# Moving the read of the output projection from VectorE to ScalarE in a two-layer gated attention kernel

## The diff under test

ScalarE reads the projection from PSUM in both layers, after the exponential of the same slot; it scales by gamma in layer 0 and only copies in layer 1. GpSimd adds layer 1's bias in SBUF, ahead of its two other operations. Layer 0's last two items go into ScalarE's queue at place 3 of layer 1's gate pass.

```diff
-                if sparse and k == 0 and n == 0:
-                    late(act)
+                if sparse and k == 0:
+                    late(act, n)
...
         gate_in, new = flat(pair_of(g_in, i)), flat(pair_of(x_old, i))
+        if biased:
+            biased_s = s_scaled[:, i % 2].rearrange("p (j d) -> p j d", d=D)
+            bias = small[:, S_PB:S_PB + D].unsqueeze(1).broadcast_to([P, 2, D])
+            nc.gpsimd.tensor_tensor(biased_s, biased_s, bias, ALU.add).then_inc(bias_added, 1)
+            pool.wait_ge(bias_added, no + 1)
         nc.gpsimd.tensor_tensor(gate_in, s_scaled[:, i % 2], gate_in, ALU.mult).then_inc(gated, 1)
...
-    def late_scalar(act):
-        high_attention(act, B - 1, 1, 1)
+    def scale_out(act, b, i):
+        act.wait_ge(small_full, small_count(("o", i), b))
+        after(act, gated, b * 4 + i - 1)
+        scale = 1.0 if biased else gammas[:, 5:6]
+        nc.scalar.activation(s_scaled[:, i % 2], small_at_bank(("o", i), b), ACT.Copy, scale=scale).then_inc(s_done, 1)
+
+    def late_scalar(act, n):
+        if n == 0:
+            high_attention(act, B - 1, 1, 1)
+        if n == 3:
+            for _, i in BEHIND:
+                scale_out(act, B - 1, i)
...
                     exponential(b, g, n)
+                    if here and here[0][0] == "o":
+                        scale_out(act, here[1], here[0][1])
...
-    def scale_out(dve, b, i):
-        dve.wait_ge(small_full, small_count(("o", i), b))
-        after(dve, gated, b * 4 + i - 1)
-        out, ps_small = s_scaled[:, i % 2], small_at_bank(("o", i), b)
-        if biased:
-            bias = small[:, S_PB:S_PB + D]
-            for j in range(2):
-                ins = nc.vector.tensor_tensor(out[:, j * D:(j + 1) * D], ps_small[:, j * D:(j + 1) * D],
-                                              bias, ALU.add)
-            ins.then_inc(s_done, 1)
-        else:
-            nc.vector.tensor_scalar(out, ps_small, gammas[:, 5:6], None, ALU.mult).then_inc(s_done, 1)
-
     def late_vector(dve):
-        for _, i in BEHIND:
-            scale_out(dve, B - 1, i)
+        pass
...
                 for n in range(SLOTS):
-                    here = small_at(b, g, n)
-                    if here and here[0][0] == "o":
-                        scale_out(dve, here[1], here[0][1])
...
-            heads_1.late_scalar(act)
+            for n in (0, 3):
+                heads_1.late_scalar(act, n)
```

More of the change, by code:

```diff
@@ L1078, in attention_pass @@
     out_stored = [sem("out_stored_even"), sem("out_stored_odd")]
+    if biased:
+        bias_added = sem("bias_added")
     s_done, gated, x_added = sem("s_done"), sem("gated"), sem("x_added")
```

## What the kernel has to compute

```python
xn = _layernorm(x)
s = _L0_attn_ref(xn, wq, wk, wv, wo)      # ternary weights, ends in matmul(out, w_eff.T) * gamma
g = _silu(_L0_ffn_ref(xn, w1, w2, w3))
x = x + s * g
xn = _layernorm(x)
s = _L1_attn_ref(xn, ...)                 # ends in out @ W_proj + b_proj
g = _silu(_L1_ffn_ref(xn, ...))
x = x + s * g
```

## Baseline

| | |
|---|---|
| median of 3 runs | 1630.99 us (1627.9 to 1635.42) |
| profiled execution | 1639.16 us, span 1637.4 us, granted clock 0.968 |
| PE / DVE / ACT / POOL busy | 1497.8 / 1260.2 / 939.9 / 481.7 us |
| chain that ended last, by engine | PE 77%; DVE 12%; DMA 3%; issue 3%; ACT 2%; POOL 1% |
| 1200 to 1600 us (attention of layer 1), busy of 400 us | PE 393.77, DVE 341.57, ACT 282.87, POOL 152.56 |
| ScalarE, PSUM tile of 128x512 (L533) | 594 ns each |
| VectorE, layer 0's scaled read of 128x512 (L1407) | 751 ns each, 16 times |

### One profiled run, no edit

How to read it: one execution, slowest core, us unless ns; L and a number is a source line. 1 busy time by engine, 2 the same in 40 slices (tenths; PEclk the granted TensorE clock), 3 DMA queues, 4 the chain that set the end, 5 groups by cost and what they waited for, 6 DMA issues and landing times.

```text
span 1637.4 us, 52097 instructions
## 1 busy us (share of the span) xinstructions
PE 1497.8 (91%) x22426; PEld 973.3 (59%) x22426; DVE 1260.2 (77%) x1923; ACT 939.9 (57%) x1354; POOL 481.7 (29%) x647
## 2 busy tenths in 40 slices
PE   4999998999999999878999999795799999999996
PEld 3877774555555555446888888674455545555543
DVE  7665746898988897727888888677589888898871
ACT  4654453776776776763344444321377677676674
POOL 1454441235334343431000000000133433433434
PEclk9999998999999999998999999888799999999999
DMA  3468712424516434023122221405543352452401
GB/s 112 134 156 186 184 66 67 109 69 103 127 43 146 84 83 150 3 66 110 33 79 78 78 79 66 82 23 125 80 103 76 90 131 51 110 119 48 115 4 52
DMA packets 119974, 148.21 MB, mean 91 GB/s; under 512 B 10721, under 2 KB 92769, under 8 KB 119393
## 3 DMA queue, kind: packets, MB, share of 16 engines
q1 hardware_dynamic: 119744, 144.88, 35.0%
HBM read 93.19 MB, written 50.86 MB: 88 GB/s over the span
## 4 chain that ended last, share of the span: by engine, by line
PE 77%; DVE 12%; DMA 3%; issue 3%; ACT 2%; SPq 1%; POOL 1%; POOLq 0%; DVEq 0%; ACTq 0%
PE ps L1486 15%; PE ps L1528 14%; PE ps L1550 14%; PE ps L807 12%; PE ps L844 9%; DVE max_in L1378 5%; PE ps L818 4%; PE ps L1490 3%; PE ps L1464 3%; PE ps L829 2%; ACT a_probs L1350 1%; DMA a_stack<-in_ones 1%; PE ps L1454 1%; SPq L1146 1%; PE ps L776 1%
## 5 line engine op out<-in xcount | busy, mean ns | idle before, releaser
L1378 DVE TENSOR_REDUCE max_in<-ps 128x2 f32<-128x1024 f32 (+3 forms) x768 | 703.4, 948 | 154.9 <-PE ps L1486 90.8
L1350 ACT ACTIVATE a_probs<-ps 128x1024 f32<-128x1024 f32 (+3 forms) x768 | 599.4, 809 | 274.1 <-PE ps L1528 271.4
L1486 PE MATMUL ps<-a_stack 96*32 96x512 bf16 (+5 forms) x5736 | 427.0, 331 | 48.3 <-DVE max_in L1378 17.6
L1528 PE MATMUL ps<-a_stack 99*32 99x512 bf16 (+3 forms) x6144 | 391.5, 331 | 9.5 <-DMA a_stack<-maxT 3.7
L1550 PE MATMUL ps<-a_probs,a_v 128*17 128x512 f32 (+3 forms) x3072 | 322.7, 493 | 3.1 <-DVE a_turned L1418 1.0
L1486 PEld LDWEIGHTS ps<-a_stack 96*32 96x32 bf16 (+1 forms) x5736 | 164.7, 97 | 252.0 <-issue 93.9
L807 PE MATMUL ps<-f_xT,f_up 128*128 128x512 f32 (+1 forms) x1152 | 294.5, 407 | 12.8 <-DVE f_xT L637 4.4
L1283 POOL TENSOR_SCALAR_AFFINE_SELECT a_probs<-a_probs 128x512 f32<-128x512 f32 x256 | 165.7, 647 | 383.9 <-ACT a_probs L1350 383.9
L807 PEld LDWEIGHTS ps<-f_xT,f_up 128*128 128x128 f32 (+1 forms) x1152 | 216.7, 192 | 69.2 <-DVE f_hid L656 7.3
L1490 PE MATMUL ps<-causal,ident_b 128*32 128x128 bf16 (+1 forms) x3820 | 219.2, 222 | 0.0
L1528 PEld LDWEIGHTS ps<-a_stack 99*32 99x32 bf16 x6144 | 136.3, 97 | 122.5 <-DVE max_in L1378 35.2
(11 more groups left out here) (99 smaller groups left out, 1317.9 us busy)
## 6 DMA issues: line engine op xcount, KB each, us to landing
a_stack<-qk_parts SPq DMA_DIRECT2D x384, 128.0 KB
qk_parts<-f_parts SPq DMA_DIRECT2D x32, 768.0 KB, 5.9
values<-f_v_out SPq DMA_DIRECT2D x16, 544.0 KB, 4.3
a_v<-values SPq DMA_DIRECT2D x64, 136.0 KB, 2.5
gate<-f_g_out SPq DMA_DIRECT2D x16, 512.0 KB, 3.0
a_g_in<-gate SPq DMA_DIRECT2D x32, 256.0 KB, 3.8
f_x_in<-in_x SPq DMA_DIRECT2D x8, 512.0 KB, 4.5
a_x_old<-in_x SPq DMA_DIRECT2D x16, 256.0 KB, 2.9
```

The source lines that it names most:

```text
L1350: nc.scalar.activation(probs[:, at:at + 2, 0:w], pair_at(("E", no), w), ACT.Exp).then_inc(exp_done, 1)
L1378: nc.vector.tensor_reduce(max_in[:, gn % 2, piece, 2 * p:2 * p + 2, i], pair_at(("M", no), w), AX.X, ALU.max).then_inc(max_taken, 1)
L1486: ins = nc.tensor.matmul(out[c:c + strip], q_stack[g][0:PRODUCTS, head, i * P + c:i * P + c + strip], k_stack[g][0:PRODUCTS, head, piece * ...
L1528: ins = nc.tensor.matmul(out[c:c + VW], k_stack[g][0:PRODUCTS + MAXROWS, head, j * P + c:j * P + c + VW], q_stack[g][0:PRODUCTS + MAXROWS, ...
```

## A guess before measuring

TensorE was taken to bound the kernel where the change acts (busy 393.77 of 400 us). The terms 4.5 + 1 + 1 + 1.7 + 0.7 + 2.6 - 4 gave 7.5 us slower; with some slack, 1637 us, range 1626 to 1647 us.

## Timing with the edit

The kernel now needs 0.92% more time.

The kernel takes 1644.88 us (median of 6 runs) against 1629.85 us (6 runs of the kernel before). The ratio is 1.0092, with a 95% interval of 1.0073 to 1.011: about 15 us slower, between 12 and 18. Two executions, one of the kernel before and one of the kernel with the read put ahead, took about 2147 us at a granted clock of 0.652 and enter no ratio. TensorE has the same work as before, VectorE has 23 us less, ScalarE 17 us and GpSimd 21 us more.

The account below looks back on a forecast made before the run.

Parts of the forecast that it names:

- the outcome that was given the largest chance: Whole kernel: time within 0.5% of before, chance 0.46; faster by over 0.5% had 0.14, slower by over 0.5% had 0.40.
- Layer 0, 1 us forecast: Batch ends in layer 0, with two GpSimd operations: TensorE waits a few tenths for the mask, three times, 1 us.
- fit into its idle time: ScalarE: its 32 added reads of about 0.6 us each fit into its idle time; no cost was counted.
- 4.5 + 1 = 5.5 us forecast: Layer 1: late mask stalls TensorE 1.5 us at three batch ends; other in-loop items add 1 us in all.
- 1.7 + 0.7 + 2.6 = 5.0 us forecast: Last group 1.7 us, before the last transposes 0.7, very end 2.6 for six GpSimd operations instead of four.
- VectorE's relief: Both layers: VectorE loses about 25 us of reads, from which TensorE was credited 2 us per layer.

## Review

### Why the prediction had the direction right and the size wrong

The main cause of the 15 us (1630 to 1645 us, ratio 1.0092) is the place of the read in ScalarE's queue. It stands behind the exponential of its slot, and that exponential needs scores that TensorE only makes after the projection. So the read starts 1.6 us after those scores begin (372.73 and 374.32 in layer 0), TensorE waits one slot later for the part of PSUM (the bank) that the projection still holds, and GpSimd starts late. With the read put ahead of the exponential and nothing else altered, the kernel was only 0.18% slower than before (interval -0.07% to +0.43%), and the stretches with projections took 147.73 us in layer 0 and 182.31 us in layer 1, against 153.48 and 189.46 us with the change and 147.70 and 182.14 us before.

The 1644.88 us lie within the stated 1626 to 1647 us, but the outcome that was given the largest chance, a time within 0.5% of before, did not come. Point by point, with what the forecast of 7.5 us more (given as 1637 us after some slack) had said:

- **Layer 0, 1 us forecast, 5.8 us measured.** This step failed. It priced only the mask that GpSimd does late, and left out the PSUM bank. No wait for a mask shows in layer 0's loop; waits for the read make 4.5 of the 5.8 us. At one boundary TensorE waited 1.36 us for the read that ended at 375.00, and went on at 375.14. A second run shows that it is the bank and not ScalarE's extra work: with VectorE doing the reads as before but behind a maximum, TensorE waited 2.08 us at that place and the kernel became 2.1% slower.
- **ScalarE's 32 reads "fit into its idle time".** In amount they do: with the reads ahead of the exponentials and the bias left out, both layers took the time of before. But ScalarE's idle time lies ahead of the exponential, while it waits for scores (1.11 us ahead of the one at 373.40), and the read was put behind it. The Trainium skill, page "PSUM — Partial Sum Buffer", section "Engine vs sequencer instructions", says that the queues of ScalarE, VectorE and GpSimd are strictly first in, first out. The trace agrees: with its projection done at 372.80, the read began only at 374.32, behind the exponential that had begun at 373.40.
- **Layer 1, 4.5 + 1 = 5.5 us forecast for GpSimd's third operation, 7.3 us measured.** The mechanism was there, and nearly to the time: counted from the transposition of row maxima before it, the mask was forecast to end after 15.67 us and ended after 15.64 us. It held TensorE up for 1.06 us where I had forecast 1.5, as TensorE came to it about 0.5 us later than before. But with the addition left out 3.8 us stayed, the wait for the bank again, so the masks make 3.5 us of the 7.3. That 5.5 is near 7.3 is in part luck: the masks were put too high and the bank at nothing. And with the read placed early, the addition costs nothing in the layers: the mask ended at 1268.20, 0.04 us ahead of its use.
- **The end, 1.7 + 0.7 + 2.6 = 5.0 us forecast, 4.7 us measured.** The sum held, its first two parts did not. Counted from the last transposition of row maxima, VectorE's last transposition but one began 0.8 us later than before (1.7 forecast), its last one a further 1.4 us later (0.7 forecast), and the end came a further 2.5 us later (2.6 forecast). With the read placed early 3.0 us of the 4.7 stay, and with the addition left out none, so GpSimd's operation is the larger part there.
- **VectorE's relief, 2 us credited per layer, none measured.** With both causes of loss removed (the read early, the addition left out), the stretches of the two layers took 147.73 and 182.11 us, against 147.70 and 182.14 us before, though VectorE had some 23 us less to do. In layer 1 TensorE waited 2.0 us for VectorE's maxima, in 7 waits of at most 0.3 us, and still 2.0 us in 7 waits with the reads gone from VectorE: the reads had not caused them.

The terms came to 7.5 us, the measured parts to 17.8. Of the 10.3 us between, 4.8 are layer 0, 4.0 the relief that did not come and 1.8 layer 1, less 0.3 at the end.

### What to carry to other kernels

When an instruction that frees a buffer moves to another engine, look first at what stands ahead of it in that engine's queue, and when the buffer's next user wants it; the busy time of the engines does not show this. Here one exchange of two neighbouring instructions was worth 12 of 15 us (1.0092 against 1.0018). The Trainium skill, page "Perfetto Trace Analysis", section "Matmuls", says to let independent matmul groups rotate through PSUM banks so that emptying one overlaps the next group's matmuls; this kernel rotates, and its trace adds that the rotation only hides a read that ends before the bank comes round, here one to three slots later (TensorE waited 1.36 us where it did not).

### What was not expected

- Spans also differ outside the stretches that the change touches. The stretch of layer 0 that is left out above took 28.83 us in the kernel with the read put ahead, and 33.36 us in the one that also leaves out layer 1's bias, though both have the same layer 0. In the slower one TensorE stopped in the middle of a group of eight matmuls (timeline):

```profile
642.16 0.62 PE L1483 MATMUL ps<-a_stack 96*32 96x512 bf16 x7
...
645.90 0.53 PE L1483 MATMUL ps<-a_stack 96*32 96x512 bf16 x1 [3.11 <-issue]
```

  No release is shown for these 3.11 us, and in the 5 us behind them the granted clock was 0.66 on average, part of it at the lower of its two levels; in the faster kernel it stayed at 1.00 there. The cause stays open. It is why the marks are compared here and not single spans.
- ScalarE's read with a scale taken from a tile took 681 ns, the plain one 592 ns: 89 ns for the operand. The Trainium skill, page "ScalarE: Activation LUTs", section "What ACT_TABLE_LOAD costs", gives about 93 ns for each such pointer operand, and the trace agrees.
